# A three-layer graph network on one core: other orders in the gated stage, and biases copied into PSUM instead of multiplied in

## The chip, the cores and the metric

The kernel runs on one core of a Trainium2 chip. Its engines are TensorE (PE in the profile, its weight loads PEld), VectorE (DVE), ScalarE (ACT), GpSimd (POOL) and SyncE (SP, which only issues DMA here). The metric is the device time of one execution in microseconds. The kernel before took 2990.65 us in the median of 3 runs (2988.92 to 2993.26).

## The reference

There are 50,000 nodes with 256 numbers each, and 25,000 edges. Three things are computed one after another.

```python
h = relu(layernorm(x))
# gated layer
e = (relu(raw @ ew1 + eb1) @ ew2 + eb2) * (clip(polarity, 0, 1) + 0.01)
msg = relu(h[src] + e @ lew + leb)
t = h + segment_sum(msg, dst)
h1 = layernorm(t @ w1 + b1) * ln_g + ln_b
x = x + relu(h1) @ w2 + b2
# two mean layers, from h = relu(layernorm(x))
for W, b, g, beta in ((W0, b0, g0, beta0), (W1, b1, g1, beta1)):
    z = (h + segment_sum(h[dst], src) / max(degree, 1)) @ W.T + b
    h = silu(layernorm(z) * g + beta)
out = x + h
```

## The kernel before

Nodes are handled in 196 tiles of 256 (128 lanes, two nodes in each). Every stage is a software pipeline that `in_order` writes out: each engine has a list of pairs (lag, function), and in step s it calls each function, in the order of the list, for tile s - lag. So a list fixes the order of an engine's queue, and lags say how many steps a piece of work trails the tile's start. Engines meet only at semaphores. In the diff's notation a wait `wait_ge(h1_done, k + 1)` means that tile k is done.

The first stage (`edge_stage`) makes the messages of the edges and numbers them into slots, so that each tile can gather its messages with an indirect DMA of POOL. It also loads the weights and prepares biases: b1 and the two biases of the mean layers (bb0, bb1) are cut into three bf16 parts, which lie in lanes 0, 32 and 64 of a bf16 tile `bias3` (lines 668 to 696). The rows of the mean layers' weights and their biases are centred, so that the layer norm there needs no mean. ScalarE's queue issues those loads. The stage ends when POOL has scattered all the slots and SP has read them back.

The gated stage (`gated_block`) does the following with tile k. VectorE takes the statistics of x, ScalarE writes the normalised h (`h_out`), VectorE makes a 0/1 matrix (`one_hot`), TensorE transposes h and adds the messages (`turn_and_sum`), ScalarE copies that to SBUF (`ht_out`), TensorE multiplies by w1 (`first`), VectorE takes statistics of the product, ScalarE writes the normalised z (`z_out`), TensorE transposes it (`turn`), ScalarE applies gain, bias and relu (`r_out`), TensorE multiplies by w2 (`second`) on top of b2, which ScalarE has copied into the PSUM bank (`put_b2`), VectorE adds x (`residual`) and takes statistics, ScalarE writes the normalised h2 (`h2_out`). The statistics of three tiles at three points are joined: once per step VectorE averages them (`aggregate`), ScalarE takes one square root (`root`), and VectorE makes the reciprocal and the product `nm` (`factors`), which z, h and h2 of the next step need. Beside this VectorE numbers the edges' other ends (`read_rank`, whose width grows by one with each tile, and `place`), and POOL scatters those slots and gathers messages. SP loads x and stores x1 and h2.

In `first` the bias comes from a product of a matrix of ones with `bias3["b1"]`, two per tile, in front of the products with w1 (line 1125). h1 has two PSUM banks, o (the product with w2) two.

Each mean layer (`mean_block`, named B and C) gathers neighbours with POOL (two indirect DMAs per tile), TensorE sums them with a one-hot matrix (`aggregate`, line 1398), VectorE divides and adds h (`mean`, tile `hm`), TensorE transposes (`turn`) and multiplies with W (`layer`, with the same kind of bias product, line 1417), VectorE multiplies by the gain (`by_gain`, tile `u`), ScalarE squares and sums (`square`). The root is taken once for a group of G tiles, since Sqrt and Silu lie in different tables of ScalarE, and each change of function loads a table. Then VectorE scales (`scale`, tile `v`) and ScalarE applies silu (tile `y`). In B, y is stored; in C, VectorE adds x1 (`residual`, tile `res`) and that is stored. The buffers of rows have R = 6 places.

The orders before, in the lines that the change touches:

```python
pe:  in_order(K, [(2, turn_and_sum), (5, second), (4, turn), (2, first)])
act: in_order(K, [(4, z_out), (1, h_out), (2, ht_out), (7, h2_out), (4, put_b2), (4, r_out), (0, root, STEPS)])
dve: in_order(K, [(LH, stats_h), (6, residual), (1, read_rank), (LX, stats_x), (LY, stats_y),
                  (1, one_hot), (0, aggregate, STEPS), (1, place), (0, factors, STEPS)])
```

Of the kernel before, what the change touches and what calls it, by code (L numbers as in the profile page):

```python
# [19 lines left out]
SC = 10  # L20
# [51 lines left out]
def program(nc, x, src, dst, attr, ew1, eb1, ew2, eb2, lew, leb, w1, b1, ln_g, ln_b, w2, b2,  # L72
# [23 lines left out]
    with whole:  # L96
        def keep(name, shape, dt):
# [11 lines left out]
        bias3 = {n: keep(n + "_3", [P, D], BF16) for n in ("b1", "bb0", "bb1")}  # L109
# [3 lines left out]
                for n in ("g0", "beta0", "g1", "beta1", "b2")}  # L113
# [17 lines left out]
        edge_stage(nc, dict(N=N, E=E, EC=EC, LAST=LAST, NT=NT), e, ident, ones16, eps, w_sb, bias3, lng_sb, lnb_sb, wide,  # L131
# [5 lines left out]
        gated_block(nc, N, PAIRS, TAIL, ident, ones16, eps, w_sb, bias3, wide["b2"], lng_sb, lnb_sb, lane_of["dst"],  # L137
                    row_of["dst"], lane_of["src"], row_of["src"], x, msg_rows, x1_rows, h2_rows, banks, e, slots["src"])
        crowded_tiles(nc, "B", "src", EC, crowd, iota, lane_of, row_of, rows[0:MR + N, :], 0, banks)
        mean_block(nc, "B", N, PAIRS, TAIL, iota, ident, ones16, eps, w_sb["wt0"], bias3["bb0"],  # L140
# [3 lines left out]
        mean_block(nc, "C", N, PAIRS, TAIL, iota, ident, ones16, eps, w_sb["wt1"], bias3["bb1"],  # L144
# [3 lines left out]
def edge_stage(nc, dims, e, ident, ones16, eps, w_sb, bias3, lng_sb, lnb_sb, wide, slots, lane_of, row_of, x, msg_rows,  # L148
# [8 lines left out]
    with own:  # L157
# [6 lines left out]
        def sem(name):  # L164
# [3 lines left out]
        names = ("b1", "bb0", "bb1")  # L168
        raw = {n: sb(n + "_raw", [P, D]) for n in names}
        part = {n: sb(n + "_part", [P, D], BF16) for n in names}  # L170
        part2 = {n: sb(n + "_part2", [P, D], BF16) for n in names}
        left = {n: sb(n + "_left", [P, D]) for n in names}
        centred = [(w_sb[n][:, f, :], f"{n}_{f}") for n in ("wt0", "wt1") for f in range(2)]
        centred_biases = [(raw[n][:, :], n) for n in ("bb0", "bb1")]
# [75 lines left out]
        biases_in = sem("biases_in")  # L250
# [48 lines left out]
        split = sem("split")  # L299
# [9 lines left out]
                 for n, j in (("b2", 0), ("b2", 1), ("g0", 0), ("g0", 1), ("beta0", 0), ("g1", 0), ("g1", 1),  # L309
                              ("beta1", 0))]  # L310
        CLEARED_BY_DVE = 3 + 3 + 2

        with nc.Block() as block:
# [242 lines left out]
            def _(dve):  # L556
# [3 lines left out]
                for n in names:  # L560
                    dve.memset(raw[n][:, :], 0.0).then_inc(cleared, 1)
# [5 lines left out]
                for n in names:  # L567
                    dve.memset(bias3[n][:, :], 0.0).then_inc(split, 1)
# [100 lines left out]
                def centre_and_split():  # L669
                    dve.wait_ge(biases_in, 16 * len(names))  # L670
# [10 lines left out]
                    dve.wait_ge(split, len(names))  # L681
                    for n in names:
                        dve.tensor_copy(part[n][:, :], raw[n][:, :]).then_inc(split, 1)
                    dve.wait_ge(split, 2 * len(names))
                    for n in names:
                        dve.tensor_tensor(left[n][:, :], raw[n][:, :], part[n][:, :], ALU.subtract).then_inc(split, 1)
                    dve.wait_ge(split, 3 * len(names))
                    for n in names:
                        dve.tensor_copy(part2[n][:, :], left[n][:, :]).then_inc(split, 1)
                    dve.wait_ge(split, 4 * len(names))  # L690
                    for n in names:
                        dve.tensor_tensor(raw[n][:, :], left[n][:, :], part2[n][:, :], ALU.subtract).then_inc(split, 1)
                    dve.wait_ge(split, 5 * len(names))
                    for n in names:
                        for lane, of in ((0, part), (32, part2), (64, raw)):
                            dve.tensor_copy(bias3[n][lane:lane + 1, :], of[n][lane:lane + 1, :])
# [77 lines left out]
                def between(k):  # L774
                    if k == 4:
                        list_crowded("dst")
                    if k == 6:
                        centre_and_split()
# [207 lines left out]
def gated_block(nc, N, K, TAIL, ident, ones16, eps, w_sb, bias3, b2_wide, lng_sb, lnb_sb, lane_of, row_of,  # L986
# [5 lines left out]
    with own:  # L992
# [28 lines left out]
        ht_ps, h1_ps, o_ps, zt_ps = banks[0:2], banks[2:4], banks[4:6], banks[6]  # L1021
# [24 lines left out]
        h1_done = sem("h1_done")  # L1046
        z_ready = sem("z_ready")
# [9 lines left out]
        with nc.Block() as block:  # L1057
# [46 lines left out]
            def _(pe):  # L1104
# [45 lines left out]
                for b in o_ps:  # L1150
                    last = pe.matmul(b[:, :], ones16[:, :], zero[:, :], start=True, stop=True)
                last.then_inc(opened, 1)
                in_order(K, [(2, turn_and_sum), (5, second), (4, turn), (2, first)])

            @block.scalar
            def _(act):
# [23 lines left out]
                def z_out(k):  # L1180
                    wait(act, zt_done, k - 1)
                    normalise(k + LH, GH, ACT.Identity, z[k % 2], h1_ps[k % 2], z_ready)
# [382 lines left out]
```

## Time and profile before

| | us |
|---|---|
| median of 3 runs | 2990.65 |
| the profiled execution | 2989.8 |
| its span | 2988.0 |
| PE busy | 2705.6 (91%) |
| DVE busy | 2463.3 (82%) |
| ACT busy | 2335.2 (78%) |
| POOL busy | 1872.7 (63%) |

The profile shows one execution. An engine's busy time is the union of its instructions' spans. The first stage lasts to about 497 us, the gated stage to about 1640, layer B from 1645 to about 2295, layer C from 2320 to 2988. In the timelines each row has start, duration, engine, line, operation, output <- inputs, count, and in brackets the idle time of the engine before it with what ended it. Neighbouring operations of ScalarE or VectorE overlap by up to 0.1 us, so a row's cost to its engine is better read from one start to the next. In DVE rows `SCALAR_TENSOR_TENSOR picked_src` is `read_rank`, `TENSOR_TENSOR x1b` the residual; a second ACT function on the same tile is counted in the row (x2).

### The profile page before, as it was taken

The page shows a single profiled execution, that of the slowest core. Times are in us where ns is not written, and L with a number is a line of the kernel's source. Part 1 is how long each engine was busy: PE and PEld are TensorE (multiplying, and loading weights), DVE is VectorE, ACT ScalarE, POOL GpSimd, SP SyncE. Part 2 cuts the span into 40 slices and gives each one's busy share as a digit, 9 for nine tenths or more (in the row PEclk, how much of TensorE's full clock was granted, in tenths as well). Part 3 has the DMA queues.
Part 4 walks back from the last instruction along what each step waited for, and adds up shares of the span by engine and source line. Part 5 has one row for each costly group of instructions (what it writes and reads, how often), then busy time and mean ns, then how long its engine had stood idle before and what let it go on. Part 6 is the DMA issues. An engine that isn't in the chain of part 4 may idle for free. (4 is left out here: it accounts for less than half of the span.)

```text
span 2988.0 us, 58078 instructions
## 1 busy us (share of the span) xinstructions
PE 2705.6 (91%) x15107; PEld 2220.0 (74%) x15107; DVE 2463.3 (82%) x8574; ACT 2335.2 (78%) x5452; POOL 1872.7 (63%) x1764
## 2 busy tenths in 40 slices
PE   5777761999999999999998899999997899999997
PEld 2444441888888888888886788888886688888886
DVE  7999971777777777777776688888887699999998
ACT  0467671888888888888887588888888588888888
POOL 7677776655555555555552766666662788888883
PEclk8889995999999999999999899999999999999999
DMA  5234341455555555555553566666664688888886
GB/s 150 80 128 135 126 137 50 140 165 164 164 162 161 162 161 163 164 164 164 163 162 132 168 202 208 200 200 206 202 200 141 211 284 285 283 284 284 284 284 213
DMA packets 314088, 548.20 MB, mean 183 GB/s; under 512 B 78809, under 2 KB 81670, under 8 KB 313633
## 3 DMA queue, kind: packets, MB, share of 16 engines
q1 hardware_dynamic: 233654, 438.90, 44.6%
q0 software_dynamic: 76832, 103.25, 12.4%
q10 hardware_dynamic: 3274, 2.32, 0.5%
q8 instruction: 127, 2.08, 0.3%
q14 instruction: 201, 1.65, 0.2%
HBM read 389.65 MB, written 231.65 MB: 208 GB/s over the span
## 5 line engine op out<-in xcount | busy, mean ns | idle before, releaser
L1384 POOL DMA_INDIRECT C_nb<-rows,row_of_src x392 | 502.8, 1283 | 120.9 <-issue 106.4
L1384 POOL DMA_INDIRECT B_nb<-rows,row_of_src x392 | 394.4, 1006 | 228.2 <-PE psum L1398 159.3
L1088 POOL DMA_INDIRECT mb<-rows,row_of_dst x392 | 398.5, 1016 | 128.4 <-issue 121.3
L1095 POOL DMA_INDIRECT slots_src<-entry_src,places_src x196 | 199.7, 1019 | 386.6 <-DVE places_src L1273 376.2
L1127 PE MATMUL psum<-w_sb,ht 128*128 128x256 f32 x1568 | 394.6, 381 | 0.0
L1419 PE MATMUL psum<-wt_sb,B_ht 128*128 128x256 f32 x1568 | 392.8, 380 | 0.0
L1419 PE MATMUL psum<-wt_sb,C_ht 128*128 128x256 f32 x1568 | 392.8, 380 | 0.0
L1145 PE MATMUL psum<-w_sb,r 128*128 128x256 f32 x1568 | 371.1, 380 | 3.3 <-ACT r L1188 3.3
L1145 PEld LDWEIGHTS psum<-w_sb,r 128*128 128x128 f32 x1568 | 283.0, 190 | 34.2 <-ACT r L1188 3.8
L1127 PEld LDWEIGHTS psum<-w_sb,ht 128*128 128x128 f32 x1568 | 270.4, 193 | 43.7 <-issue 0.3
L1419 PEld LDWEIGHTS psum<-wt_sb,C_ht 128*128 128x128 f32 x1568 | 267.3, 190 | 45.4
L1419 PEld LDWEIGHTS psum<-wt_sb,B_ht 128*128 128x128 f32 x1568 | 267.3, 190 | 45.4
L1166 ACT ACTIVATE z<-psum,nm,rs 128x256 f32<-128x256 f32 x392 | 199.8, 560 | 121.9 <-DVE nm L1256 121.9
L1116 PE MATMUL psum<-hotA,mb 128*128 128x128 f32 x1568 | 273.0, 276 | 0.0
L394 POOL DMA_INDIRECT xg<-in_x_dram,xrow_of_src x196 | 207.6, 1059 | 69.2 <-issue 58.8
L1116 PEld LDWEIGHTS psum<-hotA,mb 128*128 128x128 f32 x1568 | 238.3, 192 | 14.7 <-issue 0.2
L1254 DVE RECIPROCAL rs<-sd 128x6 f32<-128x6 f32 x202 | 38.7, 192 | 245.0 <-ACT sd L1160 245.0
L1398 PE MATMUL psum<-C_nb,C_hot 128*128 128x256 f32 x784 | 203.6, 382 | 28.8 <-DMA C_nb<-rows,row_of_src 25.1
L1398 PE MATMUL psum<-B_nb,B_hot 128*128 128x257 f32 x784 | 206.4, 386 | 22.4 <-DMA B_nb<-rows,row_of_src 21.1
L1114 PE MATMUL psum<-ident,h 128*128 128x128 f32 x784 | 214.6, 274 | 7.3 <-DMA mb<-rows,row_of_dst 7.3
L1417 PE MATMUL psum<-bb,ones 128*128 128x256 bf16 x784 | 213.7, 273 | 4.7 <-ACT C_squares L1444 2.4
L1166 ACT ACTIVATE h2b<-x1b,nm,rs 128x256 f32<-128x256 f32 x392 | 213.0, 595 | 1.8 <-DVE nm L1256 1.8
(243 smaller groups left out, 7064.8 us busy)
## 6 DMA issues: line engine op xcount, KB each, us to landing
xb<-in_x_dram SPq DMA_DIRECT2D x195, 256.0 KB, 2.9
x_rows<-x1b SPq DMA_DIRECT2D x195, 256.0 KB
rows<-h2b SPq DMA_DIRECT2D x195, 256.0 KB
B_hb<-rows SPq DMA_DIRECT2D x195, 256.0 KB, 3.9
rows<-B_y SPq DMA_DIRECT2D x195, 256.0 KB, 2.5
C_hb<-rows SPq DMA_DIRECT2D x195, 256.0 KB, 4.2
C_xb<-x_rows SPq DMA_DIRECT2D x195, 256.0 KB, 3.7
out_dram<-C_res SPq DMA_DIRECT2D x195, 256.0 KB, 4.2
```

The source lines that it names most:

```text
L394: pool.indirect_dma_start(out=xg[k % R][:, u, :], out_offset=None, in_=x, in_offset=bass.IndirectOffsetOnAxis(ap=xrow[:, n:n + 1], axis=0) ...
L1088: pool.indirect_dma_start(out=mb[k % MR][:, j, :], out_offset=None, in_=msg_rows, in_offset=bass.IndirectOffsetOnAxis(ap=row_of[:, 2 * k + ...
L1095: pool.indirect_dma_start(out=slots, out_offset=bass.IndirectOffsetOnAxis(ap=places[:, n:n + 1], axis=0), in_=entry[:, n, :], in_offset=No ...
L1114: pe.matmul(to, h[k % 2][:, j * D + f * P:j * D + (f + 1) * P], ident[:, :], is_transpose=True, start=True, stop=False)
L1116: last = pe.matmul(to, mb[k % MR][:, j, f * P:(f + 1) * P], hot[k % 2][:, j, :], start=False, stop=True)
L1127: last = pe.matmul(to, ht[k % 2][:, f, j, :], w_sb["w1"][:, f, :], start=False, stop=(f == 1))
L1145: last = pe.matmul(o_ps[k % 2][:, j * D:(j + 1) * D], r[k % 2][:, f, j, :], w_sb["w2"][:, f, :], start=False, stop=True, skip_group_check= ...
L1166: last = act.activation(to[:, j * D:(j + 1) * D], of[:, j * D:(j + 1) * D], func, bias=nm[s % 2][:, m:m + 1], scale=rs[s % 2][:, m:m + 1])
L1384: pool.indirect_dma_start(out=nb[k % R][:, j, 0:D], out_offset=None, in_=table, in_offset=bass.IndirectOffsetOnAxis(ap=row_of[:, 2 * k + j ...
L1398: last = pe.matmul(agg_ps[k % 2][:, j, 0:WIDE], hot[k % 2][:, j, :], nb[k % R][:, j, 0:WIDE], start=True, stop=True)
L1417: pe.matmul(part, ones16[:, :], bias[:, :], start=True, stop=False)
L1419: last = pe.matmul(part, ht[k % 2][:, f, j, :], w[:, f, :], start=False, stop=(f == 1))
```

## The change

In the gated stage the orders of TensorE, ScalarE and VectorE change; h1 gets a third PSUM bank; VectorE copies b1 (spread over all lanes) into that bank ahead of the products (`put_b1`), which then add to it. In the mean layers ScalarE copies the bias into the bank (`seed`) behind the squares; groups have 6 tiles instead of 3, u has 12 buffers instead of 6, and scale, silu, residual and store trail by three more tiles. A product with zeros opens each bank once, so that later products add to what is in it. In the first stage b1, bb0 and bb1 are loaded spread over all lanes, twice side by side, and the cutting into three parts is gone.

```diff
@@ edge_stage
-        CLEARED_BY_DVE = 3 + 3 + 2
+        CLEARED_BY_DVE = 3 + 2
-        centred_biases = [(raw[n][:, :], n) for n in ("bb0", "bb1")]
+        centred_biases = [(wide[n][:, f * D:(f + 1) * D], f"{n}_{f}") for n in ("bb0", "bb1") for f in range(2)]
-                    for n in names:
-                        act.dma_start(raw[n][0:65:32, :], a[n].partition_broadcast(3)).then_inc(biases_in, 16)
...
@@ gated_block
-        ht_ps, h1_ps, o_ps, zt_ps = banks[0:2], banks[2:4], banks[4:6], banks[6]
+        ht_ps, h1_ps, o_ps, zt_ps = banks[0:2], banks[2:5], banks[5:7], banks[7]
                 def first(k):
                     pe.wait_ge(ht_ready, k + 1)
-                    wait(pe, z_ready, k - 1)
+                    pe.wait_ge(h1_biased, k + 1)
                     for j in range(2):
-                        to = h1_ps[k % 2][:, j * D:(j + 1) * D]
-                        pe.matmul(to, ones16[:, :], bias3["b1"][:, :], start=True, stop=False)
+                        to = h1_ps[k % 3][:, j * D:(j + 1) * D]
                         for f in range(2):
-                            last = pe.matmul(to, ht[k % 2][:, f, j, :], w_sb["w1"][:, f, :], start=False, stop=(f == 1))
+                            last = pe.matmul(to, ht[k % 2][:, f, j, :], w_sb["w1"][:, f, :], start=False, stop=True,
+                                             skip_group_check=True)
-                for b in o_ps:
+                for b in h1_ps + o_ps:
                     last = pe.matmul(b[:, :], ones16[:, :], zero[:, :], start=True, stop=True)
-                in_order(K, [(2, turn_and_sum), (5, second), (4, turn), (2, first)])
+                in_order(K, [(2, first), (4, turn), (1, turn_and_sum), (5, second)])
-                in_order(K, [(4, z_out), (1, h_out), (2, ht_out), (7, h2_out), (4, put_b2), (4, r_out), (0, root, STEPS)])
+                in_order(K, [(2, ht_out), (5, put_b2), (4, z_out), (1, h_out), (7, h2_out), (4, r_out), (0, root, STEPS)])
+                def put_b1(k):
+                    wait(dve, z_ready, k - 2)
+                    if k == 0:
+                        dve.wait_ge(opened, 1)
+                    dve.tensor_copy(h1_ps[k % 3][:, :], b1_wide[:, :]).then_inc(h1_biased, 1)
-                in_order(K, [(LH, stats_h), (6, residual), (1, read_rank), (LX, stats_x), (LY, stats_y),
-                             (1, one_hot), (0, aggregate, STEPS), (1, place), (0, factors, STEPS)])
+                in_order(K, [(LH, stats_h), (LX, stats_x), (6, residual), (LY, stats_y), (1, one_hot), (1, put_b1),
+                             (0, aggregate, STEPS), (2, place), (1, read_rank), (0, factors, STEPS)])
@@ mean_block
-    R, G = 6, 3
+    R, RU, G, SC = 6, 12, 6, 13
-                    in_order(K, [(0, load), (9, load_residual), (15, store)])
+                    in_order(K, [(0, load), (12, load_residual), (18, store)])
-                    in_order(K, [(0, load), (14, store)])
+                    in_order(K, [(0, load), (17, store)])
                 def layer(k):
                     pe.wait_ge(ht_ready, k + 1)
-                    wait(pe, ss_done, k - 1)
+                    pe.wait_ge(seeded, k + 1)
                     for j in range(2):
-                        part = z_ps[k % 2][:, j * D:(j + 1) * D]
-                        pe.matmul(part, ones16[:, :], bias[:, :], start=True, stop=False)
...
+                def seed(k):
+                    wait(act, ss_done, k - 1)
+                    act.activation(z_ps[k % 2][:, :], bias_wide[:, :], ACT.Copy).then_inc(seeded, 1)
-                in_order(K, [(4, ht_out), (SC + 1, silu), (7, root), (6, square)])
+                in_order(K, [(4, ht_out), (SC + 1, silu), (7, root), (6, square), (4, seed)])
```

SC, the lag of `scale`, was 10.

## Rows read from the trace of the kernel before

**Rows 1.** Busy time by stretch: gated stage, layer B, layer C.
```profile
core 0: us, PE busy (x) PEld busy (x) DVE busy (x) ACT busy (x) POOL busy (x), PEclk, DMA share, GB/s
700.00:1500.00 800.00, 789.24 (x4779) 672.04 (x4778) 623.85 (x2806) 712.01 (x1545) 428.86 (x422) 1.00 0.51 163
1700.00:2200.00 500.00, 500.00 (x2767) 428.16 (x2766) 437.12 (x1281) 425.13 (x1077) 311.21 (x310) 1.00 0.66 203
2400.00:2900.00 500.00, 500.00 (x2769) 428.26 (x2768) 493.95 (x1129) 425.41 (x1079) 404.87 (x311) 1.00 0.89 284
```

**Rows 2.** Timeline, TensorE and its loads, one tile of the gated stage.
```profile
1005.84 0.10 PEld L1125 LDWEIGHTS psum<-b,ones 128*128 128x128 bf16 x1 [0.31 <-ACT ht L1177]
...
1006.83 0.27 PE L1125 MATMUL psum<-b,ones 128*128 128x256 bf16 x1
...
1006.93 1.03 PE L1127 MATMUL psum<-w_sb,ht 128*128 128x256 f32 x4
...
1007.80 0.27 PE L1114 MATMUL psum<-ident,h 128*128 128x128 f32 x1
...
1010.86 0.60 PE L1135 MATMUL psum<-ident,z 128*128 128x128 f32 x4
...
1011.52 0.10 PEld L1125 LDWEIGHTS psum<-b,ones 128*128 128x128 bf16 x1 [0.30 <-ACT ht L1177]
```

**Rows 3.** Timeline, ScalarE in the same tile.
```profile
1005.20 0.58 ACT L1177 ACTIVATE ht<-psum 128x512 f32<-128x512 f32 x1
...
1006.66 0.59 ACT L1199 ACTIVATE psum<-b_wide 128x512 f32<-128x512 f32 x1
...
1007.18 1.01 ACT L1188 ACTIVATE r<-psum,lnb_sb,lng_sb 128x256 f32<-128x256 f32 x2
...
1008.08 0.30 ACT L1160 ACTIVATE sd<-mv,eps 128x6 f32<-128x6 f32 x1
...
1008.99 1.02 ACT L1166 ACTIVATE z<-psum,nm,rs 128x256 f32<-128x256 f32 x2 [0.62 <-DVE nm L1256]
```

**Rows 4.** Timeline, VectorE in the gated stage, and a copy at its end.
```profile
1003.80 0.67 DVE L1263 TENSOR_TENSOR x1b<-psum,xb 128x512 f32<-128x512 f32 x1
...
1004.39 0.71 DVE L1267 SCALAR_TENSOR_TENSOR picked_src<-keys_src,earlier_src 128x480 bf16<-128x480 f32 x1
...
1008.50 0.19 DVE L1254 RECIPROCAL rs<-sd 128x6 f32<-128x6 f32 x1 [1.23 <-ACT sd L1160]
...
1642.20 0.36 DVE L1280 COPY row_of_src<-both_src 128x392 int32<-128x392 int32 x1
```

**Rows 5.** Timeline, one tile of layer C.
```profile
2600.31 1.03 PE L1398 MATMUL psum<-C_nb,C_hot 128*128 128x256 f32 x4
...
2602.91 0.87 DVE L1523 SCALAR_TENSOR_TENSOR C_v<-C_u,C_rs,beta_wide 128x256 f32<-128x256 f32 x2
...
2603.57 1.03 PE L1398 MATMUL psum<-C_nb,C_hot 128*128 128x256 f32 x4
...
2603.84 0.69 DVE L1505 TENSOR_TENSOR C_u<-psum,g_wide 128x512 f32<-128x512 f32 x1
```

**Rows 6.** Groups: POOL's gathers in C and B; busy, mean ns, idle before.
```profile
L1384 POOL DMA_INDIRECT C_nb<-rows,row_of_src x390 | 500.8, 1284 | 119.5 <-issue 106.1 <-PE psum L1398 13.4
...
L1384 POOL DMA_INDIRECT B_nb<-rows,row_of_src x390 | 392.3, 1006 | 226.8 <-PE psum L1398 159.3 <-issue 67.5
```

**Rows 7.** Timeline, VectorE at the end of the first stage.
```profile
490.21 0.57 DVE L806 TENSOR_TENSOR lane_of_dst<-empty,slot_lane_shift 128x392 f32<-128x392 int32 x1 [43.61 <-DMA empty<-slots_dst]
```

**Rows 8.** Timeline, ScalarE in layer B around the two table loads.
```profile
1902.36 0.60 ACT L1451 ACTIVATE B_ht<-psum 128x512 f32<-128x512 f32 x1 [1.41 <-PE psum L1419]
...
1903.49 1.28 ACT L1433 ACT_TABLE_LOAD   x1
...
1904.79 0.30 ACT L1433 ACTIVATE B_sd<-B_ss,eps 128x6 f32<-128x6 f32 x1
...
1905.70 0.59 ACT L1451 ACTIVATE B_ht<-psum 128x512 f32<-128x512 f32 x1
...
1908.87 0.60 ACT L1451 ACTIVATE B_ht<-psum 128x512 f32<-128x512 f32 x1
```

More of the change, by code:

```diff
@@ L19 @@
 NO_LANE = 512
-SC = 10
 NO_ROW = 1 << 20
@@ L112, in program @@
         wide = {n: keep(n + "_wide", [P, (1 if n[0:4] == "beta" else 2) * D], F32)
-                for n in ("g0", "beta0", "g1", "beta1", "b2")}
+                for n in ("g0", "beta0", "g1", "beta1", "b1", "b2", "bb0", "bb1")}
         lane_of = {side: keep(f"lane_of_{side}", [P, NT], F32) for side in ("dst", "src")}
@@ L130, in program @@
                  count=crowd["count"], tiles=crowd["tiles"])
[L131 removed]
+        edge_stage(nc, dict(N=N, E=E, EC=EC, LAST=LAST, NT=NT), e, ident, ones16, eps, w_sb, lng_sb, lnb_sb, wide,
                    slots, lane_of["dst"], row_of["dst"], x, msg_rows, psum,
@@ L143, in program, with edge_stage @@
         crowded_tiles(nc, "C", "src", EC, crowd, iota, lane_of, row_of, rows, N, banks)
-        mean_block(nc, "C", N, PAIRS, TAIL, iota, ident, ones16, eps, w_sb["wt1"], bias3["bb1"],
+        mean_block(nc, "C", N, PAIRS, TAIL, iota, ident, ones16, eps, w_sb["wt1"], wide["bb1"],
                    wide["g1"], wide["beta1"], lane_of["src"], row_of["src"], rdeg, y_rows, rows, x1_rows, out, psum)
-def edge_stage(nc, dims, e, ident, ones16, eps, w_sb, bias3, lng_sb, lnb_sb, wide, slots, lane_of, row_of, x, msg_rows,
+def edge_stage(nc, dims, e, ident, ones16, eps, w_sb, lng_sb, lnb_sb, wide, slots, lane_of, row_of, x, msg_rows,
                psum, a):
@@ L1280, in _, with mean_block @@
                 dve.tensor_copy(row_of_src[:, :], both[:, :, 1])
-def mean_block(nc, name, N, K, TAIL, iota, ident, ones16, eps, w, bias, g_wide, b_wide, lane_of, row_of, rdeg,
+def mean_block(nc, name, N, K, TAIL, iota, ident, ones16, eps, w, bias_wide, g_wide, b_wide, lane_of, row_of, rdeg,
                own_rows, table, residual_rows, result, psum):
     last_layer = residual_rows is not None
-    R, G = 6, 3
+    R, RU, G, SC = 6, 12, 6, 13
     WIDE = D if last_layer else D + 1
@@ L1331, in mean_block @@
         z_done = sem("z_done")
+        zeroed = sem("zeroed")
+        opened = sem("opened")
+        seeded = sem("seeded")
         ss_set = sem("ss_set")
@@ L1413, in layer @@
                     pe.wait_ge(ht_ready, k + 1)
-                    wait(pe, ss_done, k - 1)
+                    pe.wait_ge(seeded, k + 1)
                     for j in range(2):
-                        part = z_ps[k % 2][:, j * D:(j + 1) * D]
-                        pe.matmul(part, ones16[:, :], bias[:, :], start=True, stop=False)
                         for f in range(2):
-                            last = pe.matmul(part, ht[k % 2][:, f, j, :], w[:, f, :], start=False, stop=(f == 1))
+                            last = pe.matmul(z_ps[k % 2][:, j * D:(j + 1) * D], ht[k % 2][:, f, j, :], w[:, f, :],
+                                             start=False, stop=True, skip_group_check=True)
                     last.then_inc(z_done, 1)
+                pe.wait_ge(zeroed, 1)
+                for b in z_ps:
+                    last = pe.matmul(b[:, :], ones16[:, :], zero[:, :], start=True, stop=True)
+                last.then_inc(opened, 1)
                 in_order(K, [(1, aggregate), (3, turn), (5, layer)])
@@ L1501, in by_gain @@
                 def by_gain(k):
-                    wait(dve, v_ready, k - R + 1)
+                    wait(dve, v_ready, k - RU + 1)
                     dve.wait_ge(z_done, k + 1)
-                    dve.tensor_tensor(u[k % R][:, :], z_ps[k % 2][:, :], g_wide[:, :], ALU.mult).then_inc(u_ready, 1)
+                    dve.tensor_tensor(u[k % RU][:, :], z_ps[k % 2][:, :], g_wide[:, :], ALU.mult).then_inc(u_ready, 1)
                 def invert(k):
@@ L1522, in scale @@
                         m = 2 * (k % G) + j
-                        last = dve.scalar_tensor_tensor(out=v[k % 2][:, half], in0=u[k % R][:, half],
+                        last = dve.scalar_tensor_tensor(out=v[k % 2][:, half], in0=u[k % RU][:, half],
                                                         scalar=rs[k // G % 2][:, m:m + 1], in1=b_wide[:, :],
```

51 lines of the change are left out of this document (13 added, 38 removed).

## The prediction

> **What bounds the kernel now.** I read the busy time by stretch first [rows 1]. In the middle of the gated stage TensorE is busy 99%, ScalarE 89%, VectorE 78%; in both mean layers TensorE is busy the whole time, and in layer C VectorE is at 99% and DMA at 0.89. So all three long stages look bound by TensorE, and I go to the timelines to see which one is. Each stage handles 196 tiles.
>
> Gated stage. One tile takes 5.68 us (1005.84 to 1011.52) and TensorE's queue sits idle 0.30 us of it, always in front of the bias product, waiting for `ht` [rows 2]. So TensorE has slack and something else closes the loop: ScalarE [rows 3]. Its order is z, h, ht, h2, put_b2, r, root, and then it waits 0.62 us for `nm`: from the root at 1008.08 to the next z at 1008.99 are 0.91 us, in which VectorE makes the reciprocal and `nm`, and z stands first in the queue. No other row of a tile carries an idle time. VectorE idles 1.23 us per tile, waiting for that root [rows 4].
>
> Mean layers. In C the aggregates start at 2600.31 and 2603.57, 3.26 us apart, with no gap between the products; B's tiles come at the same pace. VectorE ends `v` at 2603.78 and starts `u` at 2603.84 [rows 5], so it has only some 0.15 us of slack there (0.06 of gap, and the 0.09 by which two operations that don't wait overlap, as the residual and the next do in [rows 4]). POOL's gathers in C take 1.28 us against 1.01 in B, with 0.30 us of issue each, and wait for TensorE only 13.4 us in all [rows 6].
>
> The first stage ends on POOL: VectorE waits 43.61 us for the list of slots, which is read back when POOL's scatters are through [rows 7].
>
> **The change, part by part.**
>
> *Gated stage, bias product out.* Each `ones16` product holds TensorE 0.10 to 0.11 us (1006.83 to 1006.93) [rows 2], two per tile: -0.21 us. With the idle 0.30 us gone too TensorE needs 5.68 - 0.30 - 0.21 = 5.17 us per tile. Part of the 0.30 is the ordinary distance of a weight load behind the transposes of `turn` (1010.86, with 0.66 to the next product), so 5.17 to 5.24.
>
> *Gated stage, ScalarE's order.* ht and put_b2 now stand between root and z. put_b2 costs 0.52 us from start to start, ht about 0.50 (0.58 long, less the overlap), the root 0.30 [rows 3]. Together 1.3 us, which cover the 0.91 us that `nm` needs, so the 0.62 us wait goes and ScalarE needs 5.69 - 0.62 = 5.07 us per tile.
>
> *Gated stage, VectorE.* It works 5.69 - 1.23 = 4.46 us per tile. put_b1 comes on top: a 128x512 f32 copy from SBUF into PSUM. The trace has no VectorE write into PSUM. Lower bound: a 392-word copy within SBUF takes 0.36 us [rows 4], scaled to 512 words 0.47, less 0.08 overlap: 0.4. Upper bound from the rows: the residual over 512 words with PSUM as a source, 0.67 long, 0.59 from start to start. I take 0.59, since it touches PSUM as put_b1 does. VectorE: 5.05 us per tile here, 4.86 to 5.13 by the bounds. read_rank grows with the tile (0.71 us at 480 columns, up to 584 at the end, in proportion +0.11), so 5.2 at the end.
>
> So the floors are TensorE 5.17 to 5.24, VectorE 5.05 to 5.2, ScalarE 5.07: TensorE becomes the bound. Does a chain forbid it? turn_and_sum moves from lag 2 to lag 1 and now needs this step's h and one_hot. Count from E, the end of `second`: the residual starts at E+0.25, y statistics, one_hot end about E+1.95, put_b1 2.5, aggregate 3.0, root 3.3 (r waits for the transposed z until 2.4 and takes 0.9), nm 4.1, ht and put_b2 behind root, z 4.7, which is 0.5 before the next E. TensorE does `first` 0 to 1.75 (1005.84 to 1007.80, less 0.21) and `turn` to 2.2, so turn_and_sum at 2.2 finds one_hot (1.95) and h (1.5). No link is late, but several have only 0.2 us. I take 5.26 us per tile: 0.42 x 196 = 82 us gained. The third h1 bank is what lets put_b1 wait for the z of three tiles before, which is done by then. POOL's place is one step later; it idles over a microsecond per tile here (busy 429 of 800 us [rows 1]) and the scatters only have to end by the stage's end. The queue of SP keeps its lags.
>
> *Mean layers, bias product out.* -0.21 us: 3.26 becomes 3.05 for TensorE. In return ScalarE gets `seed`, 0.52 us as put_b2 has in [rows 3], and from groups of 6 half as many table loads. ScalarE's tiles start at 1902.36, 1905.70 and 1908.87: 3.34 and 3.17 us in the two tiles that hold the two loads of a group; the wait of 1.41 shows a tile without loads to be 3.26 - 1.41 = 1.85, start to start about 1.75 [rows 8]. So a pair of loads costs 6.51 - 3.5 = 3.0 us. Per group of six: 6 x (1.75 + 0.52) + 3.0 = 16.6 us, against 6 x 3.05 = 18.3: no bound on average. But `layer` now waits for the seed behind the squares. Counted from an aggregate's start, ScalarE begins its tile at 0.2 and the seed is ready at about 2.6; the layer that needs it starts one tile and 1.3 us later (aggregate and turn stand ahead of it, 3.26 less the 1.95 of a layer with its bias), at 4.35. In the two load tiles ScalarE does 3.34 + 3.17 + 2 x 0.52 = 7.6 us and the second seed ends about 7.9 us after the first step's start, where 3.05 + 4.35 = 7.4 is allowed: a stall of 0.5 us per group, 0.08 per tile. B: 3.13, gain 0.13 x 196 = 25 us; bounds 3.05 (41 us) and 3.20 (12 us, with the stall twice as long).
>
> C has VectorE on top: 3.26 - 0.15 = 3.11 us. And POOL, as it runs now, 2 x (1.28 + 0.30) = 3.16 us [rows 6]. I take 3.16: gain 0.10 x 196 = 19 us. Bounds: 3.05 (nothing but TensorE, 41 us) and 3.26 (0, if POOL's gathers stretch further with the load on DMA).
>
> *Pipeline depth.* Scale, silu and residual trail by three more tiles. After the last product three more tiles remain: in C 3 x (0.78 for `v` + 0.60 for the residual) = 4 us of VectorE, in B 3 x 0.8 = 2.4: +6.5 us. The products that open the banks, seven of 512 columns in three stages, at twice a bias product of 256 each: 7 x 0.21 = 1.5 us.
>
> *First stage.* The splitting of the three biases leaves VectorE, and two more rows of statistics, averages and subtractions come. POOL ends the stage with VectorE waiting [rows 7], and none of POOL's work changes: 0, within -3 to +3. The wider bias loads, three more on ScalarE's queue net, end long before the centring uses them.
>
> **Sum**, against the profiled execution (2989.8 us, span 2988.0, and 0.9 below the median of the runs): -82 - 25 - 19 + 6.5 + 1.5 = -118: 2871.8, I say 2871.
>
> **Rivals.**
> 1. TensorE is the bound everywhere: gated 5.20 (-94), B and C 3.05 (-82), +8: 2822. For: no gap between its products in [rows 5]. Against: VectorE and POOL in C.
> 2. The freed time is half lost to the tight links: gated 5.45 (-45), B 3.20 (-12), C 3.26 (0), +8: 2941. For: turn_and_sum has 0.2 us of slack behind one_hot. Against: a late link repeats only if its cycle is as long as a tile, and the cycle residual to root to z to turn_and_sum to residual, some 9.3 us, spans two tiles, 10.5.
> 3. Slower: put_b1. It lies in VectorE's chain in front of aggregate, root and z. If a VectorE write into PSUM cost c, the stage would run at 4.46 + c. The mean layers give 25 + 19 - 8 = 36 us net, 0.18 per tile of this stage, so the whole is slower from 4.46 + c = 5.68 + 0.18, c = 1.4 us. At c = 1.6 the stage loses 0.38 x 196 = 74 us and the time is 2990 + 74 - 36 = 3028. For: no row shows such a write. Against: ScalarE's own write of the same tile costs 0.59 us, and no 512-word operation of VectorE takes over 0.69.
> 4. The table loads bind the mean layers. If each load held ScalarE twice the 1.28 us of its row, six tiles would take 16.6 + 2.6 = 19.2 us, 3.20 per tile; B and C would give 0.06 x 196 = 12 us each: 2871 + 20 = 2891. It decides from 18.3 us, 0.85 more per load. Against: from the load's start at 1903.49 to the next operation, at 1904.79, are 1.30 us, so the row's length is all it costs [rows 8].
> The Trainium skill ("ScalarE: Activation LUTs", What ACT_TABLE_LOAD costs) says that every switch is a load of 1.28 us and then a drain of 1.38, 2.66 in all: an estimate by it is 19.4 us for six tiles, 3.23 each, and 2897. The load's length agrees with the trace, the drain doesn't show in it.
>
> **Chances.** Forecast 0.60, with a range of its own of 2850 to 2892; rival 1 0.14; rival 2 0.16; rival 3 0.05; rival 4 0.03; no change 0.02. Range 2830 to 2925. Faster by over 0.2% (about what this kernel's runs can tell from none) 0.93, within 0.02, slower 0.05.
>
> **What would show it.** Gated: period 5.2 to 5.3, no idle in front of z, put_b1 near 0.6 us. Mean layers: TensorE waiting for the seed after each pair of loads, B near 3.13; in C waits behind VectorE or the gathers, 3.16. Wrong if put_b1 takes over 0.8 us, if turn_and_sum waits for one_hot in every tile, or if B doesn't speed up.

## The result: 2937 us, slower than the forecast range allowed

The changed kernel takes 2937.02 us (median of 4, 2933.87 to 2939.11) where the kernel before takes 2990.09: a ratio of 0.982, interval 0.9805 to 0.9836. The sign was right, the size was not: 53 us gained instead of 119, and the time lies above the range of 2830 to 2925. The profiled execution took 2939.11 us, its span 2937.3.

First the busy time of the same three stretches as in [rows 1] (us, then each engine's busy time with its instructions, the granted clock, DMA share, GB/s):

```profile
700.00:1500.00 800.00, 784.01 (x4635) 687.48 (x4635) 758.40 (x3043) 751.37 (x1594) 441.33 (x435) 1.00 0.53 168
1700.00:2200.00 500.00, 485.77 (x2507) 419.18 (x2505) 443.98 (x1278) 454.96 (x1177) 316.75 (x315) 1.00 0.67 207
2400.00:2900.00 500.00, 487.60 (x2507) 411.81 (x2507) 490.83 (x1121) 455.01 (x1175) 355.61 (x306) 1.00 0.90 286
```

TensorE, which the forecast made the bound, now has idle time in every stage (16 of 800 us, 14 and 12 of 500), where [rows 1] shows none in the mean layers. The granted clock is 1.00 of full speed in all three, as before, so it explains nothing. VectorE is busy 95% of the gated stretch (758 of 800 us), against 78% before.

How long a stage is can be read from the first and the last start of a product that each tile has once (us; 196 tiles, four products each). From the first to the last start are 195 periods; a stage's time per tile below is this stretch over 195. The h transposes and the two aggregates of the changed kernel:

```profile
L1377 PE MATMUL psum<-B_nb,B_hot x784: 377/380/768, 1621.0 to 2241.0; 128*128 128x257 f32 x196
L1377 PE MATMUL psum<-C_nb,C_hot x784: 379/379/767, 2281.9 to 2902.2; 128*128 128x256 f32 x196
L1083 PE MATMUL psum<-ident,h x784: 272/273/444, 509.1 to 1584.7; 128*128 128x128 f32 x196
```

| stage, first to last start | before | after | gain | forecast |
|---|---|---|---|---|
| gated | 1109.3 | 1075.6 | 34 | 82 |
| layer B | 633.3 | 620.0 | 13 | 25 |
| layer C | 632.9 | 620.3 | 13 | 19 |
| everything else | | | -9 | -8 |

**Where the gated stage closes.** One tile in the timeline, the rows of TensorE and VectorE that matter (rows between them are left out):

```profile
1001.62 1.89 PE L1095 MATMUL psum<-w_sb,ht 128*128 128x256 f32 x8
1001.92 0.69 DVE L1238 TENSOR_TENSOR x1b<-psum,xb 128x512 f32<-128x512 f32 x1
1002.72 0.75 DVE L1182 BATCH_NORM_STATS2 st<-x1b 128x6 f32<-128x256 f32 x2
1003.35 0.60 PE L1104 MATMUL psum<-ident,z 128*128 128x128 f32 x4
1003.39 0.57 DVE L1203 TENSOR_SCALAR hotA<-keys_src,lane_of_dst 128x128 f32<-128x128 f32 x2
1003.77 0.78 DVE L1232 COPY psum<-b_wide 128x512 f32<-128x512 f32 x1
1004.02 0.14 PEld L1083 LDWEIGHTS psum<-ident,h 128*128 128x128 f32 x1 [0.31 <-issue]
1004.06 0.30 PE L1083 MATMUL psum<-ident,h 128*128 128x128 f32 x1
1005.42 1.89 PE L1114 MATMUL psum<-w_sb,r 128*128 128x256 f32 x8
...
1007.15 0.59 PE L1095 MATMUL psum<-w_sb,ht 128*128 128x256 f32 x2
```

Take E = 1001.62, where `second` has ended and `first` begins. The residual starts 0.30 later, the statistics of x1b (they read what the residual writes) 0.80 after it, one_hot 0.67 after them, and one_hot ends at 1003.96, 0.57 after its start. `turn` starts at 1003.35, and where nothing is waited for the next products follow it after 0.44 us (1006.00 to 1006.44 in experiment 1), which would be 1003.79 here. But turn_and_sum starts at 1004.06, 0.10 behind the end of one_hot: it waited for it. 1.36 us later comes `second`, 1.73 after that the next E. 0.30 + 0.80 + 0.67 + 0.57 + 0.10 + 1.36 + 1.73 = 5.53 us, which is the period (1007.15 - 1001.62). The trace names the wait only as "issue", 0.31 us in front of one weight load per tile; who released it has to be read from the ends. The loop is second, residual, statistics, one_hot, turn_and_sum, second, and it closes within one period. Two of its five links, statistics to one_hot and turn_and_sum to second, are no data dependences but places in two queues.

**Where the mean layers lose.** Two tiles of B behind the second table load of a group, ScalarE and TensorE, in the same notation:

```profile
1868.05 1.28 ACT L1443 ACT_TABLE_LOAD   x1
1869.35 0.63 ACT L1443 ACTIVATE B_y<-B_v 128x512 f32<-128x512 f32 x1
1869.46 1.03 PE L1377 MATMUL psum<-B_nb,B_hot 128*128 128x257 f32 x4
1869.88 0.36 ACT L1427 ACTIVATE B_squares<-psum 128x256 f32<-128x256 f32 x1
...
1870.73 0.60 ACT L1448 ACTIVATE psum<-bb_wide 128x512 f32<-128x512 f32 x1
1871.48 1.97 PE L1396 MATMUL psum<-wt_sb,B_ht 128*128 128x256 f32 x8 [0.55 <-ACT psum L1448]
...
1873.28 1.03 PE L1377 MATMUL psum<-B_nb,B_hot 128*128 128x257 f32 x4
```

The silu behind the load delays the squares, these delay the seed, and `layer` waits for it: the aggregates are 3.82 us apart. Over a group of six TensorE loses 0.79 + 0.16 us so, and the other tiles run at 3.03 to 3.04. C has the same wait, once per group. Its VectorE waits for TensorE in one tile of a group only (21 waits, 7 us in all, between 2400 and 2800) and needs 3.11 per tile itself in between.

### The profile page after: what moved, and what is told of

Read it like the earlier page. It is cut to its first block and busy times, and to the rows that moved or that the text cites. A ratio compares the mean times of both kernels' runs of the same rounds, so it can differ in the third digit from the quotient of the medians.

```text
span 2937.3 us, 55909 instructions
## 1 busy us (share of the span) xinstructions
PE 2619.3 (89%) x13938; PEld 2165.8 (74%) x13938; DVE 2597.4 (88%) x8685; ACT 2410.7 (82%) x5646; POOL 1821.0 (62%) x1764
## 5 line engine op out<-in xcount | busy, mean ns | idle before, releaser
L1363 POOL DMA_INDIRECT C_nb<-rows,row_of_src x392 | 451.7, 1152 | 158.5 <-issue 113.9
L1396 PE MATMUL psum<-wt_sb,B_ht 128*128 128x256 f32 x1568 | 377.1, 383 | 18.8 <-ACT psum L1448 18.8
L1396 PE MATMUL psum<-wt_sb,C_ht 128*128 128x256 f32 x1568 | 377.9, 384 | 17.6 <-ACT psum L1448 17.6
L1095 PE MATMUL psum<-w_sb,ht 128*128 128x256 f32 x1568 | 372.6, 381 | 2.9 <-ACT ht L1146 2.9
L1095 PEld LDWEIGHTS psum<-w_sb,ht 128*128 128x128 f32 x1568 | 298.7, 191 | 44.4 <-ACT ht L1146 3.7
L1396 PEld LDWEIGHTS psum<-wt_sb,B_ht 128*128 128x128 f32 x1568 | 283.2, 191 | 61.2 <-issue 26.1
L1396 PEld LDWEIGHTS psum<-wt_sb,C_ht 128*128 128x128 f32 x1568 | 283.7, 191 | 57.3 <-issue 25.0
L1448 ACT ACTIVATE psum<-bb_wide 128x512 f32<-128x512 f32 x392 | 235.8, 602 | 12.3
L1135 ACT ACTIVATE h<-xb,nm,rs 128x256 f32<-128x256 f32 x392 | 213.2, 599 | 0.5 <-DVE nm L1225 0.5
L460 PE MATMUL psum<-ew_lew,e_t 128*128 128x256 f32 x392 | 128.3, 429 | 92.6 <-ACT psum L527 89.4
```

What stands on the lines that cost most here:

```text
L1135: last = act.activation(to[:, j * D:(j + 1) * D], of[:, j * D:(j + 1) * D], func, bias=nm[s % 2][:, m:m + 1], scale=rs[s % 2][:, m:m + 1])
L1363: pool.indirect_dma_start(out=nb[k % R][:, j, 0:D], out_offset=None, in_=table, in_offset=bass.IndirectOffsetOnAxis(ap=row_of[:, 2 * k + j ...
L1396: last = pe.matmul(z_ps[k % 2][:, j * D:(j + 1) * D], ht[k % 2][:, f, j, :], w[:, f, :], start=False, stop=True, skip_group_check=True)
L1448: act.activation(z_ps[k % 2][:, :], bias_wide[:, :], ACT.Copy).then_inc(seeded, 1)
```

## Experiments

Each run was timed beside the kernel before on the same chip, and its ratio is to that. The theory to be tested: the gated stage is held by the loop through one_hot, the mean layers by the seed behind silu. Cuts within the code are marked with `...`.

**1. one_hot earlier.** Two placements of one_hot in VectorE's order, nothing else:

```diff
-  in_order(K, [(LH, stats_h), (LX, stats_x), (6, residual), (LY, stats_y), (1, one_hot), (1, put_b1), ...
+  in_order(K, [(LH, stats_h), (LX, stats_x), (1, one_hot), (6, residual), (LY, stats_y), (1, put_b1), ...   # first
+  in_order(K, [(LH, stats_h), (LX, stats_x), (6, residual), (1, one_hot), (LY, stats_y), (1, put_b1), ...   # between
```

> The changed kernel with one edit: in VectorE's order of the gated stage one_hot stands in front of the residual. Theory A (a loop of one tile through two queue orders: second ends, residual, statistics of y, one_hot, turn_and_sum, second; 0.30 + 0.80 + 0.67 + 0.57 + 0.10 + 1.36 + 1.73 = 5.53 us in the trace of the changed kernel): the loop opens, VectorE's own work of 5.53 - 0.21 = 5.3 us is next, the gated stage gains 0.2 x 196 = 40 us: about 2897. Theory B (VectorE is simply full, its work is the 5.5 us): the order changes nothing, 2937 within 6.

> The changed kernel with one edit: one_hot stands between the residual and the statistics of y. Theory A: the loop loses 0.67 us, and y's statistics no longer follow the residual that they read (0.2 us of gap gone), so VectorE needs 5.1 and TensorE 5.24 us: 0.28 x 196 = 55 us, about 2882. Theory B: only the 0.2 us gap goes, 0.2 x 196 = 39 us, about 2898.

Measured 2884.51 us (ratio 0.9646, 0.9618 to 0.9674) and 2881.01 (0.9634, 0.9606 to 0.9662). The gated stage falls from 1075.6 to 1019.6 and 1018.9 us, from 5.52 to 5.23 per tile, with TensorE busy without a gap. The expectation of the second was right (2882); that of the first (2897) promised 12 us too little, since it priced VectorE's own work at 5.3 us per tile, and the stage reached 5.23. The windows of the second:

```profile
700.00:1500.00 800.00, 800.00 (x4903) 729.44 (x4902) 783.76 (x3220) 781.30 (x1686) 466.79 (x460) 1.00 0.56 178
```

The same operations as in the timeline above, in the second:

```profile
1004.27 1.89 PE L1095 MATMUL psum<-w_sb,ht 128*128 128x256 f32 x8
1004.57 0.69 DVE L1238 TENSOR_TENSOR x1b<-psum,xb 128x512 f32<-128x512 f32 x1
1005.18 0.47 DVE L1203 TENSOR_SCALAR hotA<-keys_src,lane_of_dst 128x128 f32<-128x128 f32 x2
1005.57 0.74 DVE L1182 BATCH_NORM_STATS2 st<-x1b 128x6 f32<-128x256 f32 x2
1006.00 0.60 PE L1104 MATMUL psum<-ident,z 128*128 128x128 f32 x4
1006.24 0.67 DVE L1232 COPY psum<-b_wide 128x512 f32<-128x512 f32 x1
1006.44 0.27 PE L1083 MATMUL psum<-ident,h 128*128 128x128 f32 x1
```

one_hot is through at E + 1.38 instead of E + 2.34, and turn_and_sum starts at E + 2.17, right behind `turn`. With one_hot between residual and statistics the 0.2 us between an operation and one that reads its result are filled too, but against the first placement that gives only 0.7 us of the stage: TensorE is the bound by then. These two runs alone don't settle the rival, that VectorE was simply full (95% busy, and almost never waiting). The new orders also made two of its operations 0.1 us shorter each: one_hot 0.46 to 0.47 instead of 0.57, put_b1 0.67 to 0.68 instead of 0.78. Experiment 2 settles it.

**2. Less work on VectorE, off the loop.** The statistics of x and h1 read 64 of 256 columns each:

```diff
-  last = dve.bn_stats(st[s % 2][:, 2 * group + j, :], of[:, j * D:(j + 1) * D])
+  last = dve.bn_stats(st[s % 2][:, 2 * group + j, :], of[:, j * D:j * D + (D if group == GY else 64)])
```

> The changed kernel, but the statistics of x and of h1 in the gated stage are taken over 64 of the 256 columns, which takes 4 x 0.2 = 0.8 us from VectorE per tile, all of it ahead of the residual and so outside of theory A's loop. Theory A: the period stays near 5.5 us, VectorE now idles in front of the residual; 2937 within 8. Theory B: the stage falls to TensorE's 5.24 us, about 2882.

2940.31 us (0.9833, 0.9804 to 0.9861), the gated stage 1075.9: unchanged. The freed time turns up as idle time in front of the residual, in the waits of 700 to 1500 us (us in total, times, longest):

```profile
DVE x1b L1238 <- PE psum L1114: 134.3, 144, 1.1
```

In the changed kernel that wait is 7.8 us. So 0.9 us less work per tile on VectorE moved nothing, and moving one_hot by one place gained 56 us. A full VectorE can't explain that; the loop does.

**3. Old orders, copy kept.** The three orders of the kernel before in the gated stage, with the third bank and put_b1:

```diff
-  in_order(K, [(2, first), (4, turn), (1, turn_and_sum), (5, second)])
+  in_order(K, [(2, turn_and_sum), (5, second), (4, turn), (2, first)])
...
-  in_order(K, [(2, ht_out), (5, put_b2), (4, z_out), (1, h_out), (7, h2_out), (4, r_out), (0, root, STEPS)])
+  in_order(K, [(4, z_out), (1, h_out), (2, ht_out), (7, h2_out), (4, put_b2), (4, r_out), (0, root, STEPS)])
```

> The changed kernel with the gated stage's three orders of the kernel before, but with the third h1 bank and put_b1 instead of the product. Theory (the loop of 5.69 us over ScalarE's queue, z to ht to root to nm, sets the pace there, and TensorE had 0.3 us to spare): the product's removal alone gives the stage nothing, first to last h transpose 1109 us, time 2937 + 34 = 2971. Rival (less work on TensorE shows whatever the orders): 1109 - 0.21 x 196 = 1068, time 2930.

2973.78 us (0.9947, 0.993 to 0.9963); the stage takes 1109.6 us, as before the change. ScalarE's timeline still has the wait of [rows 3]:

```profile
1003.23 1.02 ACT L1135 ACTIVATE z<-psum,nm,rs 128x256 f32<-128x256 f32 x2 [0.62 <-DVE nm L1225]
...
1008.92 1.02 ACT L1135 ACTIVATE z<-psum,nm,rs 128x256 f32<-128x256 f32 x2 [0.62 <-DVE nm L1225]
```

In the gated stage the bias copy alone is worth nothing: there the wait for `nm` sets the pace, and only the new orders removed it. The 17 us of the whole are what the mean layers gain (619.8 and 619.7 us, 13 less each) less what the rest costs.

**4. The product back, with the good order.** one_hot between, no put_b1, and a product with zeros opens each h1 bank (so b1's value is left out):

```diff
-                    pe.wait_ge(h1_biased, k + 1)
+                    wait(pe, z_ready, k - 2)
...
+                        pe.matmul(to, ones16[:, :], zero[:, 0:D], start=True, stop=False)
```

> The gated stage with the best order (one_hot between the residual and stats_y, the run that gave 2881), but without put_b1: a product of two times 256 columns opens each h1 bank again, as in the kernel before, here with zeros (b1's value is left out). Theory (at 5.20 us per tile TensorE is the bound, VectorE with 0.08 idle just behind it): the product costs its 0.21 us on TensorE, 5.41 per tile, first to last h transpose 1060 us instead of 1019, time 2922. Rival (at 5.20 VectorE is as much the bound as TensorE, and giving it 0.6 us back hides part of the product): 1019 to 1040 us, time 2881 to 2902.

2924.65 us (0.9779, 0.9762 to 0.9795), the stage 1060.1: 5.44 per tile, 0.21 more than 5.23 (the expectation's 5.41 and 5.20 are the same stretches over 196). The product costs its whole 0.21 us once TensorE is the bound: the copy is worth 44 us there and nothing in experiment 3.

**5. silu last in the mean layers.** ScalarE's order, alone in both layers; then together with one_hot between, in B only; then in both with C's residual, its load and its store one tile later (the lags of load and store are not shown):

```diff
-  [(4, ht_out), (SC + 1, silu), (7, root), (6, square), (4, seed)]
+  [(4, ht_out), (7, root), (6, square), (4, seed), (SC + 1, silu)]
...
-  [(SC + 2, residual)]        # in the third only
+  [(SC + 3, residual)]
```

> The changed kernel with one edit in the mean layers: ScalarE's order is ht, root, squares, seed, silu instead of ht, silu, root, squares, seed. Theory: what is missing in the mean layers (3.18 us per tile against TensorE's 3.04) is the seed coming late behind the two table loads of a group; with the silu and its load behind the seed, the seed of the first load tile is ready 3.7 us after the aggregate, that of the next 7.4, both in time or nearly: 3.05 to 3.08 in B (20 us), 3.11 in C by VectorE (13 us), about 2904. Rival: POOL or VectorE hold the mean layers, then no more than 5 us come.

> Two edits: in the gated stage VectorE's one_hot stands between the residual and stats_y, as in the run that gave 2881; in layer B alone ScalarE's order is ht, root, square, seed, silu, in layer C as in the changed kernel. Theory (B's stall is the seed behind silu, C's loss with that order was the residual waiting for y): first to last aggregate of B 603 us instead of 620, C 620 unchanged, time 2881 - 16 = 2865. Rival (B's gain is given back in its drain or at the start of C): 2875 to 2881.

> As the run before it, but silu stands last in layer C too, and C's residual, its load and its store trail by one more tile, so that the residual no longer wants the y of the same step. Theory (in C the late silu held the residual, and with it one_hot): C 608 us (3.10 per tile, VectorE's own work) instead of 620, one tile more at the end (+2), time 2853 to 2857. Rival (what holds C is POOL and the DMA queues, or another wait behind silu): C stays at 620 or above, 2865 or more.

The first missed its 2904: 2956.25 us (0.9886, 0.9857 to 0.9915), 19 slower than the changed kernel. B went to 603.5 as expected, but C rose from 620.3 to 652.3. Its waits between 2400 and 2800 us:

```profile
PEld psum L1377 <- DVE C_hot L1465: 35.4, 20, 1.8
PE psum L1377 <- DVE C_hm L1486: 27.9, 20, 1.4
DVE C_res L1522 <- ACT C_y L1443: 27.8, 20, 1.4
```

C's residual takes the y of the silu one position before it, and on VectorE it stands in front of one_hot and the mean. The late silu held the residual, this held one_hot and the mean, and TensorE waited for both. The expectation had followed silu's own queue and not the queue of who reads y. It is a second case of a queue's order left out of the account, as in the prediction.

The second gave 2865.44 us (0.9585, 0.9569 to 0.9601; B 604.1, C 620.3), the third 2854.44 (0.9549, 0.9533 to 0.9565; B 603.5, C 606.9), both as expected. The third is the best complete kernel here, 83 us faster than the changed one and 136 faster than the one before.

**6. No seed.** The bias of the mean layers left out:

```diff
-                    pe.wait_ge(seeded, k + 1)
+                    wait(pe, ss_done, k - 1)
...
-  (6, square), (4, seed)]
+  (6, square)]
```

> The changed kernel with the mean layers' bias left out altogether: no seed on ScalarE, the first product of a tile starts the bank, and layer waits for the squares of two tiles before. Theory (the seed behind the squares is what keeps B at 3.18 and C at 3.18): B 3.04 per tile (-27), C 3.10 by VectorE's own work (-14), time 2896. Rival (POOL's gathers and the DMA queues hold the layers, the seed only fills the wait): B and C within 5 us of 620, time 2930 to 2937.

2891.71 us (0.9672, 0.9656 to 0.9689): B 591.3 us, which is 3.03 per tile, and C 607.2, 3.11, both as expected. In C VectorE has no idle time left (2350 to 2750 us):

```profile
2350.00:2750.00 400.00, 400.00 (x2050) 331.18 (x2050) 400.00 (x919) 300.77 (x832) 321.99 (x257) 1.00 0.93 295
```

So what the layers lost was due to the seed: 29 us in B, 13 in C, where VectorE is the next limit.

**7. What bounds C then.** The third kernel of 5, with C's residual over half its columns:

```diff
-  dve.tensor_tensor(res[k % R][:, :], y[k % R][:, :], xb[k % R][:, :], ALU.add)
+  w = 2 * D if k < R else D
+  dve.tensor_tensor(res[k % R][:, 0:w], y[k % R][:, 0:w], xb[k % R][:, 0:w], ALU.add)
```

> The run of 2854 us (silu last, C's residual one tile later), with C's residual adding 256 of the 512 columns from the seventh tile on (the other columns of a buffer keep what was there). In the run of 2854 C takes 3.11 us per tile; VectorE and POOL both have no wait there other than POOL's 0.3 us of issue. Theory (VectorE's own work is the bound in C): with 0.3 us less on VectorE the tile falls to TensorE's 3.03 to 3.05, first to last aggregate of C 592 to 598 instead of 607, time 2840 to 2845. Rival (POOL's two gathers of 1.24 us with 0.30 of issue each, 3.08 to 3.11, are the bound, or the DMA queues behind them): C stays at 605 to 607, time 2852 to 2855.

2848.10 us (0.952, 0.9505 to 0.9536), C 603.6 us, 3.3 less than in the third kernel: between the two expectations. POOL now waits for TensorE where in the third kernel it had only its 0.3 us of issue (2350 to 2750 us):

```profile
POOL C_nb L1363 <- PE psum L1377: 89.6, 114, 2.1
...
PE psum L1396 <- ACT psum L1448: 3.8, 21, 0.2
```

VectorE idles too, 19 of 400 us. The size was off because TensorE's floor was taken for the next limit; now C runs at B's pace of 3.10 (603.7 us in the same run), where the seed still comes late in one tile of a group (the 21 waits above).

The run alone doesn't separate the two, since the edit relieved both: the gathers fell from 1.24 to 1.05 us as well. In the third kernel neither engine has a wait, VectorE at 400 of 400 us and POOL at two gathers of 1.24 with 0.30 of issue each. What speaks for VectorE is in its rows: its operations follow one another at the distances that they had before the change, 3.11 per tile, and a gather's length follows from where VectorE is when it starts (last section), down to 1.00, at which POOL would need 2.60. That is argued from rows; no run shortened the gathers alone.

**8. Groups of three.** The changed kernel with the old group size, buffers and lags:

```diff
-    R, RU, G, SC = 6, 12, 6, 13
+    R, RU, G, SC = 6, 6, 3, 10
```

> The changed kernel with the mean layers' groups of three tiles, u's six buffers and the shorter lags of the kernel before; the bias still comes by seed. Theory (two table loads of 1.3 us and their surroundings cost ScalarE 3.0 us per group, and with seed it works 1.75 + 0.52 per tile): 3.27 us per tile, B and C 641 us instead of 620, the shorter pipeline gives 6.5 back, time 2937 + 42 - 6.5 = 2972. Rival 1 (the stall of 0.95 us that groups of six show comes once per group of three, on 3.04): 3.36, 658 us, 3006. Rival 2 (the loads are hidden whatever the group): B and C 620, time 2930.

3020.65 us (1.0091, 1.0074 to 1.0108), slower than before the change; B 661.0, C 661.4. The theory had said 641; rival 1 came near the size (658), but its mechanism was a stall of TensorE in one tile per group. ScalarE is busy without a gap and its period is 10.22 us for three tiles:

```profile
1852.50 1.28 ACT L1416 ACT_TABLE_LOAD   x1
1853.80 0.30 ACT L1416 ACTIVATE B_sd<-B_ss,eps 128x6 f32<-128x6 f32 x1
...
1855.99 1.28 ACT L1443 ACT_TABLE_LOAD   x1
...
1857.82 0.37 ACT L1427 ACTIVATE B_squares<-psum 128x256 f32<-128x256 f32 x1
...
1858.67 0.60 ACT L1448 ACTIVATE psum<-bb_wide 128x512 f32<-128x512 f32 x1
...
1860.20 0.38 ACT L1427 ACTIVATE B_squares<-psum 128x256 f32<-128x256 f32 x1
...
1862.72 1.28 ACT L1416 ACT_TABLE_LOAD   x1
```

A tile without loads takes 2.38 us (1857.82 to 1860.20), not the 1.75 + 0.52 = 2.27 of the working, and 10.22 - 3 x 2.38 = 3.08 is the pair of loads, which had been put at 3.0. At 3.41 us per tile ScalarE is the bound, and the whole stage averages 3.39. In this order of ScalarE groups of six are needed to make room for the seed. The shorter pipeline gave back about 3 us at C's end (32.1 us from the last aggregate to the end of the span instead of 35.1), not 6.5.

## Why the prediction was wrong

*ScalarE's order, 5.07 us per tile:* right. Its 0.62 us wait is gone (experiment 3 brings it back), and at 5.23 us per tile it works 781 of 800 us, 5.11 per tile.

*VectorE with put_b1, 5.05:* the term was close; 784 of 800 us at 5.23 are 5.12. With the better order put_b1 takes 0.58 us from start to start, against 0.59 in the working; in the changed kernel as it stands 0.69. Rival 3 never came near.

*TensorE's floor, 5.17 to 5.24:* right, 5.23 measured (experiment 1).

*"turn_and_sum at 2.2 finds one_hot (1.95)":* this is the step that failed, and it cost 48 of the 66 us by which the sum missed. The clock of the working ran on spacings from start to start, 0.59 for the residual and about 0.4 for one_hot. The residual was given the spacing it has in front of an operation that does not need its result; in front of the statistics, which do, it is 0.80, and these 0.21 us are the largest part. A wait is released by an end, so one_hot, the last of the row, has to be counted with its length and not with its spacing. Its length before was 0.47, which is 0.07 more, and in this order it took 0.57, another 0.10 that no row of before shows. Together, with 0.05 for the residual's start, one_hot was ready at E + 2.34 and not at 1.95, and 0.2 us of slack had become a delay of 0.28. The prediction had named the sign itself: wrong "if turn_and_sum waits for one_hot in every tile".

*Rival 2, dismissed because "the cycle spans two tiles":* the rival was right in its link. Its time (2941) is close partly by luck: it gave the gated stage 45 us where 34 came, and layer C nothing where 13 came. It had been measured against the cycle over data alone: residual, root, z, turn_and_sum. Through the order on VectorE, one_hot of tile k stands behind the residual of tile k-5, and on TensorE `second` of tile k-4 behind turn_and_sum of tile k. So `second` of k-4 waits for `second` of k-5: a loop of one period. A queue's order is an edge like any other. The chance of 0.16 was too small for a kernel in which "several have only 0.2 us", and the range should have held 2941, as it would have with this rival at its worth.

*Seed stall of 0.5 us per group:* mechanism right, size off: 0.95. The seed starts 0.85 us after the first square (1869.88 to 1870.73) and so only when the squares' last accumulator read is through; in the program the seed waits for the squares. ht, which followed the squares before and doesn't wait for them, starts 0.72 us after the first of them, and put_b2, from which the seed's price was taken, has no squares in front. So a seed costs ScalarE 0.63 us per tile (2.38 less 1.75), not 0.52. That adds 0.22 over the two load tiles; the other 0.23 were not taken apart. B's gain was 13 us instead of 25; the stated bound of 12 held.

*C at 3.16 by POOL:* close in number, wrong in cause. C stood at 3.18 by the same seed stall; without the seed it is at 3.11 (experiment 6). 3.11 is the working's term for VectorE. POOL's 1.28 us per gather was no fixed price: it was 1.15 after the change and changes with the order of VectorE (below).

*Rest, +8:* +9. *Table loads (rival 4):* from the load at 1852.50 to the next operation are 1.30 us again. By "ScalarE: Activation LUTs", What ACT_TABLE_LOAD costs, in the Trainium skill a drain of 1.38 us would follow; it doesn't show here either.

*Slips in the working:* 3.23 us per tile, the estimate with the drain, would leave B and C a gain of 6 us each, which makes 2903 and not 2897. A seed stall twice as long would make B's period 3.22 and its gain 8 us, not 3.20 and 12. read_rank's growth in proportion to its width is 0.15 us, not 0.11. None of the three enters the sum.

## What to carry to other kernels

When work is reordered over several in-order engines, write down for each wait the end of what releases it, not the next start, add the distance by which an operation trails one whose result it reads, and follow the loops through queue positions as well as through data; a loop that closes within one period turns a delay of 0.28 us into 0.28 us times the tiles. An engine that is 95% busy and almost never waits need not be the bound: taking work off it outside the loop gave nothing, moving one operation by one place gave 56 us. And a saving on an engine is worth its price only where that engine is the bound: the same copy was worth 0 us under one order and 44 under another.

## What the runs showed of the hardware

**Two operations of VectorE, the second reading the first's result,** start 0.2 us further apart than independent ones: 0.80 from residual to statistics, 0.61 from residual to one_hot. An independent operation between the two hides it.

**POOL's gather stretches by where it starts.** In C a gather took 1.28 us before, 1.15 after, 1.24 in the third kernel of experiment 5 and 1.05 with half the residual (experiment 7). The last two have the same DMA share of 0.93, so the load on DMA alone is not the reason; they differ in VectorE's residual. The starts say more. The changed kernel, then experiment 7:

```profile
2500.62 0.42 DVE L1465 TENSOR_TENSOR C_hot<-keys_dst,lane_of_src 128x256 f32<-128x256 f32 x1
2500.88 1.03 POOL L1363 DMA_INDIRECT C_nb<-rows,row_of_src  x1 [0.50 <-issue]
...
2503.73 0.42 DVE L1465 TENSOR_TENSOR C_hot<-keys_dst,lane_of_src 128x256 f32<-128x256 f32 x1
2503.91 1.11 POOL L1363 DMA_INDIRECT C_nb<-rows,row_of_src  x1 [0.42 <-issue]
...
2506.84 0.43 DVE L1465 TENSOR_TENSOR C_hot<-keys_dst,lane_of_src 128x256 f32<-128x256 f32 x1
2506.98 1.16 POOL L1363 DMA_INDIRECT C_nb<-rows,row_of_src  x1 [0.38 <-issue]
```

```profile
2504.05 0.87 DVE L1486 SCALAR_TENSOR_TENSOR C_hm<-psum,rdeg,C_hb 128x256 f32<-128x256 f32 x2
2504.32 1.00 POOL L1363 DMA_INDIRECT C_nb<-rows,row_of_src  x1 [0.72 <-PE psum L1377]
```

The other gather of a tile starts inside `v`. The third kernel of experiment 5:

```profile
2499.87 0.87 DVE L1513 SCALAR_TENSOR_TENSOR C_v<-C_u,C_rs,beta_wide 128x256 f32<-128x256 f32 x2
2500.34 1.27 POOL L1363 DMA_INDIRECT C_nb<-rows,row_of_src  x1 [0.30 <-issue]
```

Where a gather starts inside an operation of VectorE with two inputs in SBUF, it is longer the more of that operation is still to come: 0.16, 0.24, 0.29 and 0.40 us left give 1.03, 1.11, 1.16 and 1.27, each 0.87 plus what is left. In the kernel before 0.56 us left of the residual give 1.43, again 0.87 more (the gather at 2500.53). VectorE's operations have the same length with and without a gather in them. Where a gather starts inside one that has an input in PSUM, it takes 1.00, as it does where less than 0.1 us is left, and in a few tiles where it starts together with the second half of `v` (others of these take 1.34). The Trainium skill ("SBUF — State Buffer", Who interferes with whom) says that a VectorE instruction with two SBUF inputs and a GpSimd instruction that reads SBUF exclude each other. These rows agree with it. That lengths follow VectorE's operations is shown by them; that the inputs' place is the reason is argued, since no run here changed it alone.

**A copy of 128x512 f32 from SBUF into PSUM** takes VectorE 0.67 to 0.68 us, 0.58 from start to start, in both orders of experiment 1 and in the old order of experiment 3, and 0.78, 0.69, in the changed kernel. one_hot in front of it differs likewise, 0.46 to 0.47 against 0.57. The neighbours in the queue are not the reason: in experiment 3 both have statistics and one_hot in front as in the changed kernel. Why, stays open.
